# A recommender's first stage reordered: seven lookup rounds, weight sums after them, first loads on two queues

## The chip, the cores and the metric

The kernel runs on one core of a Trainium2 chip. The metric is device time in microseconds of one execution, the median of several runs. Before the change it is 692.49 us (three runs, 692.31 to 694.32).

## What is computed

For 512 samples, 39 embedding rows of 16 floats are looked up by index (tables of 1,000, 1,250, 12,500 or 125,000 rows). Three cross layers follow, then a small network on the sums and 16 dense features:

```
e = stack([tbl_f[ids[:, f]] for f in range(39)])     # 512 x 39 x 16
xk = e
for W in (f0, f1, f2):                               # each (F*G) x 128
    z = einsum('bfd,bgd->bfgd', e, xk).reshape(b, F * G, d)
    xk = einsum('bpd,pm->bmd', z, W)                 # 128 channels
    outs.append(xk)
h = concat([sum(concat(outs), -1), dense_ctx])       # 512 x 400
h = relu(h @ W_top1 + b_top1); h = relu(h @ W_top2 + b_top2); y = h @ W_top3
```

## The kernel before

Samples go in four chunks of 128, each chunk in four groups of 32 samples (`GROUPS` is 16); a group has 32 x 16 = 512 columns. The kernel has one hand-written program for each engine, and semaphores order them; each engine does its list in order.

Start of chunk 0. The 18 large tables are read by row with indirect transfers that GpSimd issues (`gather`). The 21 small ones (1,000 and 1,250 rows) are looked up by matmul: SP loads them as `small_tables`, an index is split in a row and a place in the row (`cut`), `spread_indices` brings the row number of each sample to all partitions, `make_one_hot` compares it with the partition's number, TensorE multiplies the one-hots by the table, and `pick` on VectorE masks the place and sums (`chosen`, `looked`). ScalarE copies the result into `e_next`. A table of 1,000 rows is 125 rows of 8, one of 1,250 is 79 rows of 16 (padded to 80), so a round takes four or two tables: 3 + 5 = 8 rounds. In between, after round `W0_AFTER`, VectorE adds the two halves of the first layer's weights (`w0_s`).

The weights f0 (`w0_s`) and f1 (`w1_raw`) are split in a high part in a shorter format (`w0h`, `w1h`, written by ScalarE) and a remainder (`w0l`, `w1l`, a subtraction on VectorE; the last 19 of W1's 39 blocks on GpSimd, L422), so that three matmuls in the short format make up one of full width.

Then the rows go through DRAM. `store_laps(queue, c, gi)` writes the rows of quarter gi of chunk c, transposed, to `et_dram` (two transfers, semaphore `et_stored[gi]`). SP loads them again for group G in shifted copies: `load_base` (the unshifted rows, L319, L320), `load_part` for tiles 0 to 1, 2 to 3 and 4 to 5 (L328, L330) and `load_left` (tile 6, L342, L343). VectorE multiplies base and shifted copies to pairs (`form_first_pairs`, L666), TensorE multiplies the pairs by W0 (L956), ScalarE and VectorE split the result in `x1h` (L499) and `x1l` (L694), and layer 2 can begin. Chunk 0's quarter 0 is stored by SP, quarters 1 to 3 by ScalarE: quarter 1 ahead of `store_ep`, quarters 2 and 3 behind `load_e`. `store_ep` and `load_e` send e through DRAM once more, as multipliers for layer 2 (`e_bd`).

Layer 2 of a group has 40 units of three matmuls (L851 to L853) in four banks. Units of even blocks are multiplied by e and added up on VectorE (`fma`, L718, L722), those of odd blocks on ScalarE (`scale`, L512) and added up by GpSimd in two half-groups of six steps (`add`, L439 to L446; a step is one add for each of two tiles). TensorE may do six units before it needs ScalarE's first. `join_x2(G - 1)` adds both sums on VectorE in slot 3 of group G (L737). Meanwhile the next group's pairs are formed: ScalarE copies the base to `base_ps` (`keep_base`, L487: for group 1 ahead of its layer-2 loop, for group G + 2 in slot 8 of group G). GpSimd also gathers the next chunks' rows: `EARLY` tables of chunk 1 ahead of its adds, the others between the steps of its adds, as `gather_plan` lays out: the rest of chunk 1 over the half-groups 0 to 4, at most ceil(rest / 5) in each, from step 0 on. When chunk 1 is gathered, SP stores its quarters in group 2 (`gi == 2`).

Of the kernel before, what the change touches and what calls it, by code (L numbers as in the profile page):

```python
# [18 lines left out]
COLS = TPG * P
# [3 lines left out]
KPT = P // F  # L23
FULL = 6
KT = FULL + 1
NK = F // 2 + 1
MAIN = KPT * F
SPARE = P - MAIN
# [4 lines left out]
PARTS = [(0, 2), (2, 4), (4, FULL)]  # L33
# [14 lines left out]
H1, H2 = 512, 256  # L48
ZT = 3
DENSE = 16  # L50
DMA_ENGINES = 16
SMALL_K = {1000: 8, 1250: 16}
W0_AFTER = 3
W1_CUT = 20 * M
EARLY = 22


OLD_G, NEW_G = 5, 32
# [86 lines left out]
def build(nc, ids, tables, w0a_d, w0b_d, f1, f2, wt1_d, wtd_d, wt2_d, bt2_d, wt3_d, dense_t, rank_d, small_d, small_ids,  # L145
          out):
    per_k, batches = lookup_plan([t.shape[0] for t in tables])
    small = sum(per_k.values(), [])
# [7 lines left out]
    with ctx:  # L156
# [24 lines left out]
        shifted = sb("shifted", [P, KT, COLS])  # L181
# [16 lines left out]
        w1_raw = gs[:].rearrange("p f b -> p (f b)")[:, 0:F * M]  # L198
# [30 lines left out]


        small_ids_in = sem("small_ids_in")
        rank_in, tables_in, cut_ok, cut_f32_ok = (sem(n) for n in ("rank_in", "tables_in", "cut_ok", "cut_f32_ok"))
        mask_ok = sem("mask_ok")
        spread = sem("spread")
        one_hot = sem("one_hot")
# [10 lines left out]
        et_stored = [sem(f"et_stored{gi}") for gi in range(GPC)]  # L246
# [19 lines left out]
        def store_laps(queue, c, gi):  # L266

            rows = e_next[BPG * gi:BPG * (gi + 1), c % 2]
            lap = et_dram[c, gi].rearrange("f (b d) -> b f d", d=D)
            queue.dma_start(lap[:, 0:F, :], rows).then_inc(et_stored[gi], 16)  # L270
            queue.dma_start(lap[:, F:LAPS, :], rows[:, 0:LAPS - F, :]).then_inc(et_stored[gi], 16)

        def store_ep(queue, c):

            queue.wait_ge(ep_ready, c + 1)
            if c >= 2:
                queue.wait_ge(eblk_in, 16 * SB8 * (c - 1))
                queue.wait_ge(e_in, 16 * (c - 1))
            queue.dma_start(e_dram[c % 2], ep[:].rearrange("p d f -> p (d f)")).then_inc(ep_stored, 16)

        def load_e(queue, c):
# [4 lines left out]
                queue.wait_ge(act_scaled, SCALED * GPC * (c - 1))  # L286
            queue.dma_start(e_bd[:, c % 2], e_dram[c % 2].rearrange("(q p) f -> p q f", p=P)).then_inc(e_in, 16)

        block = ctx.enter_context(nc.Block())


        @block.sync
        def _(sp):
# [2 lines left out]
            for k in per_k:  # L296
                sp.dma_start(idx_small[k], small_ids[k]).then_inc(small_ids_in, 16)
            for k in per_k:
                sp.dma_start(small_tables[k], small_d[k]).then_inc(tables_in, 16)
            sp.dma_start(w0_a, w0a_d).then_inc(w0_in, 16)  # L300
            sp.dma_start(w0_b, w0b_d).then_inc(w0_in, 16)
            sp.dma_start(w1_raw, f1).then_inc(w1_in, 16)
            sp.wait_ge(filled, 2)
            sp.dma_start(dense_sb[0:DENSE, :], dense_t).then_inc(dense_in, 16)

            def lap_rows(G, at, dims):

                lap = et_dram[G // GPC, G % GPC]
                return bass.AP(tensor=lap.tensor, offset=lap.offset + at * COLS,
                               ap=[[n * COLS, size] for n, size in dims[:-1]] + [[1, dims[-1] * COLS]])  # L310

            def load_base(G):

# [4 lines left out]
                    sp.wait_ge(base_kept, 2 * (G - 2) + 1)  # L318
                sp.dma_start(base[0:MAIN, :], lap_rows(G, 0, [(1, F), (0, KPT), 1])).then_inc(base_in, 16)  # L319
                sp.dma_start(base[MAIN:P, :], lap_rows(G, 0, [(1, SPARE), 1])).then_inc(base_in, 16)  # L320

            def load_part(G, h):

                t0, t1 = PARTS[h]
                sp.wait_ge(et_stored[G % GPC], 32 * (G // GPC + 1))
                if G > 0:
                    sp.wait_ge(pairs_ok, KT * (G - 1) + t1)
                sp.dma_start(shifted[0:MAIN, t0:t1, :].rearrange("p t n -> p (t n)"),  # L328
                             lap_rows(G, t0, [(1, F), (FULL, KPT), t1 - t0])).then_inc(shifted_in[h], 16)
                sp.dma_start(shifted[MAIN:P, t0:t1, :].rearrange("p t n -> p (t n)"),  # L330
                             lap_rows(G, FULL * KPT + t0, [(1, SPARE), t1 - t0])).then_inc(shifted_in[h], 16)

            def load_left(G):

# [25 lines left out]
            store_laps(sp, 0, 0)  # L360
            sp.wait_ge(eblk_zero, 1)
            load_base(0)
            for h in range(len(PARTS)):
                load_part(0, h)
            load_left(0)
            load_part(1, 0)
            load_part(1, 1)
            load_base(1)
            load_part(1, 2)
            load_left(1)  # L370

            sp.wait_ge(looked_up, len(batches))
# [6 lines left out]
            for G in range(GROUPS):  # L379
                c, gi = G // GPC, G % GPC  # L380
                if gi == 2 and c + 1 < CHUNKS:
                    sp.wait_ge(gathered[(c + 1) % 2], gathers(c + 1))
                    for n in range(GPC):
                        store_laps(sp, c + 1, n)
                if G + 2 < GROUPS:
                    load_base(G + 2)
                    for h in range(len(PARTS)):
                        load_part(G + 2, h)
                    load_left(G + 2)
                if gi == 0:  # L390
                    load_eblk(c)
                if gi == 2 and c + 1 < CHUNKS:
                    store_ep(sp, c + 1)
                    load_e(sp, c + 1)
# [6 lines left out]
        def _(pool):  # L401
# [16 lines left out]
            for f in others:  # L418
                gather(0, f)

            pool.wait_ge(w1h_ok, 2)
            nc.gpsimd.tensor_tensor(w1l[:, W1_CUT:], w1_raw[:, W1_CUT:], w1h[:, W1_CUT:].bitcast(F32),  # L422
                                    ALU.subtract).then_inc(w1l_ok, 1)
            for f in range(EARLY):
                gather(1, f)

# [37 lines left out]
        def _(act):  # L464
# [1 line left out]
            zero = rank[:, 0:1]  # L466
            zeros = bass.AP(tensor=zero.tensor, offset=zero.offset, ap=[list(zero.ap[0]), [0, QS * SB8 * FG]])
            nc.scalar.copy(eblk[:].rearrange("p q n -> p (q n)"), zeros).then_inc(eblk_zero, 1)
            act.wait_ge(w1_in, 16)
            nc.scalar.copy(w1h[:, 0:W1_CUT], w1_raw[:, 0:W1_CUT]).then_inc(w1h_ok, 1)  # L470
            act.wait_ge(w0_sum, 1)
            nc.scalar.copy(w0h[:], w0_s).then_inc(w0h_ok, 1)
            nc.scalar.copy(w1h[:, W1_CUT:], w1_raw[:, W1_CUT:]).then_inc(w1h_ok, 1)

            def keep_pair_hi(G, t):

# [63 lines left out]
                    nc.scalar.copy(e_next[:, 0, f, :], looked[:, n * D:(n + 1) * D]).then_inc(looked_kept, 1)  # L540


            act.wait_ge(looked_kept, len(small))
            act.wait_ge(filled, 2)
            keep_ep(0)
            store_laps(act, 0, 1)
            store_ep(act, 0)
            act.wait_ge(w0mix_ok, 1)
            restored = slice(2 * LEFT // 32 * 32, 2 * LEFT)
            nc.scalar.copy(w0h[restored, FULL * M:], w0_s[restored, FULL * M:]).then_inc(w0h_ok, 1)  # L550
            load_e(act, 0)
            store_laps(act, 0, 2)
            store_laps(act, 0, 3)
            keep_x1_hi(0)
            keep_base(1)

# [36 lines left out]
        def _(dve):  # L593
# [2 lines left out]

            dve.wait_ge(small_ids_in, 16 * len(per_k))
            for k in per_k:
                nc.vector.tensor_scalar(cut[k][0].bitcast(I32), idx_small[k], k.bit_length() - 1, None,
                                        ALU.arith_shift_right).then_inc(cut_ok, 1)  # L600
                nc.vector.tensor_scalar(cut[k][1].bitcast(I32), idx_small[k], k - 1, None,
                                        ALU.bitwise_and).then_inc(cut_ok, 1)
            for n, k in enumerate(per_k):
                dve.wait_ge(cut_ok, 2 * n + 2)
                nc.vector.tensor_copy(cut[k][2], cut[k][0].bitcast(I32)).then_inc(cut_f32_ok, 1)
# [42 lines left out]
            for b in range(len(batches)):  # L648
                pick(b)
                if b + 2 < len(batches):  # L650
                    make_one_hot(b + 2)
                if b == W0_AFTER:
                    dve.wait_ge(w0_in, 32)
                    nc.vector.tensor_tensor(w0_s, w0_a, w0_b, ALU.add).then_inc(w0_sum, 1)

            def form_first_pairs(t):

# [94 lines left out]
            def keep_y(c):  # L752
# [2 lines left out]
                                        ALU.mult).then_inc(y_kept, 1)  # L755


            dve.wait_ge(w0h_ok, 1)
            nc.vector.tensor_tensor(w0l[:], w0_s[:, 0:FULL * M], w0h[:, 0:FULL * M].bitcast(F32),
                                    ALU.subtract).then_inc(w0l_ok, 1)  # L760
            mixed = slice(2 * LEFT // 32 * 32, R6)
            nc.vector.tensor_tensor(w0h[mixed, FULL * M:], w0_s[mixed, FULL * M:], w0h[mixed, FULL * M:].bitcast(F32),
                                    ALU.subtract).then_inc(w0mix_ok, 1)
            dve.wait_ge(w1h_ok, 1)
            nc.vector.tensor_tensor(w1l[:, 0:W1_CUT], w1_raw[:, 0:W1_CUT], w1h[:, 0:W1_CUT].bitcast(F32),
                                    ALU.subtract).then_inc(w1l_ok, 1)
            for t in range(KT):
                form_first_pairs(t)
            keep_x1_lo(0)
# [49 lines left out]
        def _(pe):  # L819
# [113 lines left out]
            pe.wait_ge(cut_f32_ok, 2 * len(per_k))  # L933
            spread_indices(0)
            spread_indices(1)
            pe.wait_ge(tables_in, 16 * len(per_k))
            for b, (k, first_f, fs) in enumerate(batches):
                pe.wait_ge(one_hot, b + 1)
                if b >= 2:
                    pe.wait_ge(masked, b - 1)  # L940
                parts = small_d[k].shape[0]
                for i in range(len(fs)):
                    n = first_f + i
                    mm = nc.tensor.matmul(l2_ps[:, 2 + b % 2, i * k * D:(i + 1) * k * D],  # L944
                                          one_hots[b % 2][0:parts, i * P:(i + 1) * P],
                                          small_tables[k][:, n * k * D:(n + 1) * k * D], start=True, stop=True)
# [125 lines left out]
```

## Time and profile before

| | us |
|---|---|
| median of three runs | 692.49 |
| the profiled execution: time / span from first to last instruction | 695.78 / 694.0 |
| TensorE matmuls busy (share of the span) | 641.9 (92%) |
| VectorE / GpSimd / ScalarE busy | 563.6 / 538.0 / 484.1 |
| first layer-2 matmul starts | 56.55 |
| chain that ended last: TensorE / VectorE | 74% / 16% |

Times inside the execution count from the start of the span. An engine's idle time stands with what ended it, as `[6.60 <-DVE xd L722]`. PE is TensorE, DVE VectorE, ACT ScalarE, POOL GpSimd; SPq and ACTq are the instructions by which SP and ScalarE issue transfers.

### The profile page before, as it was taken

To read this page: it belongs to the slowest core of one execution; us is meant where nothing else is said; L and a number is where in the kernel's file an instruction comes from. 1 tells how busy PE (TensorE), PEld (TensorE's weight loads), DVE (VectorE), ACT (ScalarE), POOL (GpSimd) and SP (SyncE) were. 2 spreads that over 40 slices of the span, in tenths; PEclk is the share of its full clock that TensorE was granted. 3 is DMA by queue.
4 is the path that set the end of the run, shared out by engine and by line. 5 is a ranking of instruction groups with operands and counts; after the bars stand their busy time and mean duration, and the time that the engine had idled before them with its cause. 6 is when DMAs were issued, how large, how long until landed. Compare 5 with 4: busy or idle time off the path is not lost.

```text
span 694.0 us, 11242 instructions
## 1 busy us (share of the span) xinstructions
PE 641.9 (92%) x2951; PEld 514.2 (74%) x2951; DVE 563.6 (81%) x1541; ACT 484.1 (70%) x1530; POOL 538.0 (78%) x523
## 2 busy tenths in 40 slices
PE   5539999969999999999999999999999999999977
PEld 5316877757777878887777878887777888887757
DVE  3937999989889798898789898899789898987440
ACT  3505888749887776768887776768887776767750
POOL 6878999949989997979889997976577666757540
PEclk9759999989999999999999999999999999999978
DMA  8297832143221231035311231035311221000000
GB/s 272 43 203 202 274 83 80 23 127 85 73 66 65 69 91 52 13 48 160 100 53 64 75 86 54 11 51 157 95 54 61 76 80 58 3 2 0 1 2 0
DMA packets 70931, 53.93 MB, mean 78 GB/s; under 512 B 55201, under 2 KB 57361, under 8 KB 70530
## 3 DMA queue, kind: packets, MB, share of 16 engines
q1 hardware_dynamic: 58482, 51.07, 25.3%
q0 software_dynamic: 4320, 1.11, 1.7%
q10 hardware_dynamic: 8064, 1.02, 1.1%
q8 instruction: 23, 0.38, 0.2%
q14 instruction: 42, 0.34, 0.2%
HBM read 49.90 MB, written 3.28 MB: 77 GB/s over the span
## 4 chain that ended last, share of the span: by engine, by line
PE 74%; DVE 16%; issue 5%; DMA 3%; ACT 1%; SPq 1%; DVEq 0%
PE l_ps L851 18%; PE l_ps L853 17%; PE l_ps L852 17%; DVE xd L722 9%; PE l_ps L864 5%; PE l_ps L872 5%; PE l_ps L829 2%; PE l_ps L830 2%; PE l_ps L831 2%; DVE xd L737 2%; DVE pl L688 2%; PE l_ps L956 1%; DMA w<-in_small 1%; PE l_ps L905 1%; PE l_ps L944 1%
## 5 line engine op out<-in xcount | busy, mean ns | idle before, releaser
L512 ACT ACTIVATE scaled<-l_ps,e_bd 128x128 f32<-128x128 f32 x1280 | 347.6, 384 | 98.4 <-PE l_ps L853 95.7
L722 DVE SCALAR_TENSOR_TENSOR xd<-l_ps,e_bd,xd 128x128 f32<-128x128 f32 x1152 | 330.5, 343 | 67.2 <-PE l_ps L853 62.4
L439 POOL TENSOR_TENSOR scaled<-scaled 128x512 f32<-128x512 f32 x192 | 246.1, 1305 | 89.2 <-ACT scaled L512 88.6
L851 PE MATMUL l_ps<-w1h,x1h 128*128 128x512 f32 (+1 forms) x640 | 281.0, 439 | 16.0 <-DVE xd L722 14.5
L853 PE MATMUL l_ps<-w1h,x1l 128*128 128x512 f32 (+1 forms) x640 | 249.9, 390 | 0.0
L852 PE MATMUL l_ps<-w1l,x1h 128*128 128x512 f32 (+1 forms) x640 | 249.8, 390 | 0.0
L851 PEld LDWEIGHTS l_ps<-w1h,x1h 128*128 128x128 f32 x640 | 121.1, 189 | 55.5 <-DVE xd L722 25.0
L413 POOL DMA_INDIRECT e_next<-in_tbl,idx_all x135 | 134.0, 993 | 28.2 <-issue 15.2
L853 PEld LDWEIGHTS l_ps<-w1h,x1l 128*128 128x128 f32 x640 | 120.6, 188 | 26.0
L852 PEld LDWEIGHTS l_ps<-w1l,x1h 128*128 128x128 f32 x640 | 121.4, 190 | 20.5
L441 POOL TENSOR_TENSOR scaled<-scaled 128x512 f32<-128x512 f32 x63 | 79.8, 1291 | 11.4 <-ACT scaled L512 10.8
L481 ACT CAST ph<-pair_ps 128x512 fp32r<-128x512 f32 (+1 forms) x105 | 67.0, 638 | 20.4 <-DVE pair_ps L680 19.8
L680 DVE TENSOR_TENSOR pair_ps<-base_ps,shifted 128x512 f32<-128x512 f32 (+1 forms) x105 | 73.2, 698 | 3.1
L872 PEld LDWEIGHTS l_ps<-gs,w 128*128 128x128 f32 x312 | 54.8, 198 | 10.0
L522 ACT COPY gs<-l_ps 128x320 f32<-128x320 f32 x62 | 47.2, 762 | 21.0 <-PE l_ps L864 21.0
L688 DVE TENSOR_TENSOR pl<-pair_ps,ph 128x512 fp32r<-128x512 f32 x90 | 61.0, 678 | 0.0
L872 PE MATMUL l_ps<-gs,w 128*128 128x128 f32 x312 | 55.6, 282 | 0.0
L864 PE MATMUL l_ps<-eblk,xd 128*128 128x320 f32 x124 | 45.3, 449 | 4.4 <-DVE xd L730 3.4
L443 POOL TENSOR_TENSOR scaled<-scaled 128x256 f32<-128x256 f32 x63 | 46.1, 757 | 0.4
L829 PE MATMUL l_ps<-ph,w0h 128*128 128x512 f32 x90 | 36.7, 408 | 0.0
L831 PE MATMUL l_ps<-ph,w0l 128*128 128x512 f32 x90 | 35.7, 397 | 0.0
L830 PE MATMUL l_ps<-pl,w0h 128*128 128x512 f32 x90 | 35.6, 396 | 0.0
(80 smaller groups left out, 410.9 us busy)
## 6 DMA issues: line engine op xcount, KB each, us to landing
shifted<-et_dram SPq DMA_DIRECT2D x48, 468.0 KB
base<-et_dram SPq DMA_DIRECT2D x16, 234.0 KB
base<-et_dram SPq DMA_DIRECT2D x92, 40.0 KB
shifted<-et_dram SPq DMA_DIRECT2D x92, 40.0 KB
gs<-in_f SPq DMA_DIRECT2D x1, 2496.0 KB, 15.2
w<-in_f SPq DMA_DIRECT2D x1, 2496.0 KB, 9.3
e_next<-in_tbl,idx_all POOLq DMA_INDIRECT x135
shifted<-et_dram SPq DMA_DIRECT2D x48, 44.0 KB
```

What stands on the lines that cost most here:

```text
L413: nc.gpsimd.indirect_dma_start(out=e_next[:, c % 2, f, :], out_offset=None, in_=tables[f], in_offset=bass.IndirectOffsetOnAxis(ap=idx_all[ ...
L439: nc.gpsimd.tensor_tensor(s[step + 1], s[step], s[step + 1], ALU.add).then_inc(pool_added, 1)
L441: nc.gpsimd.tensor_tensor(s[3], s[3], s[4], ALU.add).then_inc(pool_added, 1)
L512: last = nc.scalar.activation(scaled[:, 2 * ja + tt, i * M:(i + 1) * M], l2_ps[:, 2 + tt, i * M:(i + 1) * M], ACT.Copy, scale=e[:, FOFF[j] ...
L680: nc.vector.tensor_tensor(pair_ps[0:r, :], base_ps[0:r, :], shifted[0:r, t, :], ALU.mult).then_inc(pairs_ok, 1)
L688: nc.vector.tensor_tensor(to[0:r, n % 2, :], pair_ps[0:r, :], ph[0:r, n % 2, :].bitcast(F32), ALU.subtract).then_inc(pair_lo, 1)
L722: nc.vector.scalar_tensor_tensor(out=acc, in0=y, scalar=e_col, in1=acc, op0=ALU.mult, op1=ALU.add).then_inc(fma_done, 1)
L851: nc.tensor.matmul(y, xh, w1h[:, rows], start=True, stop=False)
L852: nc.tensor.matmul(y, xh, w1l[:, rows], start=False, stop=False)
L853: nc.tensor.matmul(y, xl, w1h[:, rows], start=False, stop=True).then_inc(y_ready, 1)
L864: nc.tensor.matmul(bank[:, 0:SB8 * FG], xd[:, q // TPG, q % TPG, :], eblk[:, q, :], start=True, stop=True).then_inc(g_done, 1)
L872: mm = nc.tensor.matmul(l3_ps[:, 0:P], w2[:, f, :], gs[:, f, :], start=(f == 0), stop=(f == F - 1))
```

## The change

- Tables of 1,250 rows are laid out as 128 rows of 10 instead of 80 of 16: three in a round, so 3 + 4 = 7 rounds. The row is the index's low seven bits, the place the rest, for both sizes. TensorE waits for each size's tables apart.
- The sum of the W0 halves stands behind the lookups on VectorE. ScalarE's copies to `w1h` stand behind its copies of the looked-up rows, `w0h` behind its first loads and `store_ep`. All of `w1l` is computed by VectorE.
- Group 0's rows: SP issues base, part 1 and leftovers, ScalarE parts 0 and 2 as soon as quarter 0 is stored, then `store_ep`. ScalarE stores quarters 1, 2 and 3 behind `load_e`.
- `EARLY` is 20 instead of 22.

```diff
-SMALL_K = {1000: 8, 1250: 16}
-W0_AFTER = 3
+SMALL_K = {1000: 8, 1250: 10}
+LO_SHIFT = 7
-EARLY = 22
+EARLY = 20
...
+        table_in = {k: sem(f"table_in{k}") for k in per_k}
...
+        def load_part(queue, G, h):
...
             sp.wait_ge(eblk_zero, 1)
             load_base(0)
-            for h in range(len(PARTS)):
-                load_part(0, h)
+            load_part(sp, 0, 1)
             load_left(0)
-            load_part(1, 0)
-            load_part(1, 1)
+            load_part(sp, 1, 0)
+            load_part(sp, 1, 1)
             load_base(1)
-            load_part(1, 2)
+            load_part(sp, 1, 2)
             load_left(1)
...
-            pool.wait_ge(w1h_ok, 2)
-            nc.gpsimd.tensor_tensor(w1l[:, W1_CUT:], w1_raw[:, W1_CUT:], w1h[:, W1_CUT:].bitcast(F32),
-                                    ALU.subtract).then_inc(w1l_ok, 1)
...
-            act.wait_ge(w1_in, 16)
-            nc.scalar.copy(w1h[:, 0:W1_CUT], w1_raw[:, 0:W1_CUT]).then_inc(w1h_ok, 1)
-            act.wait_ge(w0_sum, 1)
-            nc.scalar.copy(w0h[:], w0_s).then_inc(w0h_ok, 1)
-            nc.scalar.copy(w1h[:, W1_CUT:], w1_raw[:, W1_CUT:]).then_inc(w1h_ok, 1)
...
+            act.wait_ge(w1_in, 16)
+            nc.scalar.copy(w1h[:, 0:W1_CUT], w1_raw[:, 0:W1_CUT]).then_inc(w1h_ok, 1)
+            nc.scalar.copy(w1h[:, W1_CUT:], w1_raw[:, W1_CUT:]).then_inc(w1h_ok, 1)
             act.wait_ge(looked_kept, len(small))
             act.wait_ge(filled, 2)
             keep_ep(0)
-            store_laps(act, 0, 1)
+            load_part(act, 0, 0)
+            load_part(act, 0, 2)
             store_ep(act, 0)
+            act.wait_ge(w0_sum, 1)
+            nc.scalar.copy(w0h[:], w0_s).then_inc(w0h_ok, 1)
             act.wait_ge(w0mix_ok, 1)
             restored = slice(2 * LEFT // 32 * 32, 2 * LEFT)
             nc.scalar.copy(w0h[restored, FULL * M:], w0_s[restored, FULL * M:]).then_inc(w0h_ok, 1)
             load_e(act, 0)
-            store_laps(act, 0, 2)
-            store_laps(act, 0, 3)
+            for gi in range(1, GPC):
+                store_laps(act, 0, gi)
             keep_x1_hi(0)
             keep_base(1)
...
-                if b == W0_AFTER:
-                    dve.wait_ge(w0_in, 32)
-                    nc.vector.tensor_tensor(w0_s, w0_a, w0_b, ALU.add).then_inc(w0_sum, 1)
...
+            dve.wait_ge(w0_in, 32)
+            nc.vector.tensor_tensor(w0_s, w0_a, w0_b, ALU.add).then_inc(w0_sum, 1)
+            for n, cut_at in enumerate((slice(0, W1_CUT), slice(W1_CUT, F * M))):
+                dve.wait_ge(w1h_ok, n + 1)
+                nc.vector.tensor_tensor(w1l[:, cut_at], w1_raw[:, cut_at], w1h[:, cut_at].bitcast(F32),
+                                        ALU.subtract).then_inc(w1l_ok, 1)
             dve.wait_ge(w0h_ok, 1)
             nc.vector.tensor_tensor(w0l[:], w0_s[:, 0:FULL * M], w0h[:, 0:FULL * M].bitcast(F32),
                                     ALU.subtract).then_inc(w0l_ok, 1)
...
-            pe.wait_ge(tables_in, 16 * len(per_k))
             for b, (k, first_f, fs) in enumerate(batches):
+                if first_f == 0:
+                    pe.wait_ge(table_in[k], 16)
```

## Rows read from the trace of the kernel before

**Rows 1.** Windows: stretch, busy us (count) by engine, granted clock, DMA share, GB/s.
```profile
120.00:694.00 574.00, 551.48 (x2585) 445.54 (x2583) 472.78 (x1317) 418.04 (x1333) 436.74 (x424) 0.98 0.22 59
...
146.00:148.00 2.00, 2.00 (x6) 1.52 (x6) 1.01 (x2) 0.58 (x1) 0.00 (x0) 0.50 0.74 242
```

**Rows 2.** Chain of waits, 0 to 90 us: start, us, what.
```profile
3.22 8.33 DMA w<-in_small
...
22.50 1.08 DVE scaled L654
...
32.38 3.75 DMA et_dram<-e_next
...
45.83 9.25 PE l_ps L956 x14
...
56.55 0.47 PE l_ps L851
```

**Rows 3.** Timeline of VectorE, 0 to 85 us: start, us, instruction, [idle before].
```profile
23.50 0.68 DVE L636 TENSOR_TENSOR xp<-l_ps,base 128x512 f32<-128x512 f32 x1
...
25.54 0.67 DVE L636 TENSOR_TENSOR xp<-l_ps,base 128x512 f32<-128x512 f32 x1
...
33.33 2.83 DVE L765 TENSOR_TENSOR w1l<-gs,w1h 128x2560 fp32r<-128x2560 f32 x1
```

**Rows 4.** Timeline of GpSimd, 0 to 85 us.
```profile
24.70 0.94 POOL L413 DMA_INDIRECT e_next<-in_tbl,idx_all  x1 [0.30 <-issue]
...
34.11 2.86 POOL L413 DMA_INDIRECT e_next<-in_tbl,idx_all  x1 [0.30 <-issue]
...
63.10 2.54 POOL L439 TENSOR_TENSOR scaled<-scaled 128x512 f32<-128x512 f32 x2 [0.78 <-ACT scaled L512]
```

**Rows 5.** Timeline of SP's queue: the first stores of chunks 0 and 1.
```profile
31.99 0.34 SPq L270 DMA_DIRECT2D et_dram<-e_next  x1
...
136.51 0.33 SPq L270 DMA_DIRECT2D et_dram<-e_next  x1
```

**Rows 6.** Timeline of ScalarE: base_ps for group 1, x1h of groups 1 to 3.
```profile
58.80 0.59 ACT L487 COPY base_ps<-base 128x512 f32<-128x512 f32 x1 [3.12 <-DMA base<-et_dram]
...
84.71 0.59 ACT L499 CAST x1h<-l_ps 128x512 fp32r<-128x512 f32 x1 [0.16 <-PE l_ps L834]
...
118.10 0.59 ACT L499 CAST x1h<-l_ps 128x512 fp32r<-128x512 f32 x1 [0.16 <-PE l_ps L834]
...
159.61 0.59 ACT L499 CAST x1h<-l_ps 128x512 fp32r<-128x512 f32 x1 [0.16 <-PE l_ps L834]
```

**Rows 7.** DMA issues, 0 to 100 and 136.8 to 137 us: KB, us to landing.
```profile
w<-in_small SPq DMA_DIRECT2D x1, 704.0 KB, 5.2
...
et_dram<-e_next ACTq DMA_DIRECT2D x3, 78.0 KB, 11.0
...
et_dram<-e_next SPq DMA_DIRECT2D x1, 42.0 KB, 2.5
```

**Rows 8.** Timeline of VectorE: the joins of groups 0, 1 and 4.
```profile
102.75 1.44 DVE L737 TENSOR_TENSOR xd<-xd,xp 128x512 f32<-128x512 f32 x1
...
136.12 7.13 DVE L737 TENSOR_TENSOR xd<-xd,xp 128x512 f32<-128x512 f32 x1
...
255.73 2.97 DVE L737 TENSOR_TENSOR xd<-xd,xp 128x512 f32<-128x512 f32 x1
```

**Rows 9.** Timeline of GpSimd beside the last two joins of Rows 8.
```profile
134.22 0.95 POOL L413 DMA_INDIRECT e_next<-in_tbl,idx_all  x1 [0.16 <-POOL scaled L439]
135.19 4.99 POOL L439 TENSOR_TENSOR scaled<-scaled 128x512 f32<-128x512 f32 x4
140.15 2.47 POOL L441 TENSOR_TENSOR scaled<-scaled 128x512 f32<-128x512 f32 x2
...
255.60 2.54 POOL L439 TENSOR_TENSOR scaled<-scaled 128x512 f32<-128x512 f32 x2
```

**Rows 10.** Timeline of TensorE, 136 to 152 us: the first matmul after the join.
```profile
145.12 0.80 PE L851 MATMUL l_ps<-w1h,x1h 128*128 128x512 f32 x1 [6.60 <-DVE xd L722]
```

More of the change, by code:

```diff
@@ L50 @@
 DENSE = 16
-DMA_ENGINES = 16
-SMALL_K = {1000: 8, 1250: 16}
-W0_AFTER = 3
+SMALL_K = {1000: 8, 1250: 10}
+LO_SHIFT = 7
 W1_CUT = 20 * M
-EARLY = 22
+EARLY = 20
 OLD_G, NEW_G = 5, 32
@@ L231, in build @@
         small_ids_in = sem("small_ids_in")
-        rank_in, tables_in, cut_ok, cut_f32_ok = (sem(n) for n in ("rank_in", "tables_in", "cut_ok", "cut_f32_ok"))
+        rank_in, cut_ok, cut_f32_ok = (sem(n) for n in ("rank_in", "cut_ok", "cut_f32_ok"))
+        table_in = {k: sem(f"table_in{k}") for k in per_k}
         mask_ok = sem("mask_ok")
@@ L287, in load_e, with lap_rows @@
             queue.dma_start(e_bd[:, c % 2], e_dram[c % 2].rearrange("(q p) f -> p q f", p=P)).then_inc(e_in, 16)
+        def lap_rows(G, at, dims):
+            lap = et_dram[G // GPC, G % GPC]
+            return bass.AP(tensor=lap.tensor, offset=lap.offset + at * COLS,
+                           ap=[[n * COLS, size] for n, size in dims[:-1]] + [[1, dims[-1] * COLS]])
+        def load_part(queue, G, h):
+            t0, t1 = PARTS[h]
+            queue.wait_ge(et_stored[G % GPC], 32 * (G // GPC + 1))
+            if G > 0:
+                queue.wait_ge(pairs_ok, KT * (G - 1) + t1)
+            queue.dma_start(shifted[0:MAIN, t0:t1, :].rearrange("p t n -> p (t n)"),
+                         lap_rows(G, t0, [(1, F), (FULL, KPT), t1 - t0])).then_inc(shifted_in[h], 16)
+            queue.dma_start(shifted[MAIN:P, t0:t1, :].rearrange("p t n -> p (t n)"),
+                         lap_rows(G, FULL * KPT + t0, [(1, SPARE), t1 - t0])).then_inc(shifted_in[h], 16)
         block = ctx.enter_context(nc.Block())
@@ L298, in _ @@
             for k in per_k:
-                sp.dma_start(small_tables[k], small_d[k]).then_inc(tables_in, 16)
+                sp.dma_start(small_tables[k], small_d[k]).then_inc(table_in[k], 16)
             sp.dma_start(w0_a, w0a_d).then_inc(w0_in, 16)
@@ L304, in _ @@
             sp.dma_start(dense_sb[0:DENSE, :], dense_t).then_inc(dense_in, 16)
[L306 to L310, printed above, removed]
             def load_base(G):
@@ L320, in load_base @@
                 sp.dma_start(base[MAIN:P, :], lap_rows(G, 0, [(1, SPARE), 1])).then_inc(base_in, 16)
[L322 to L331, printed above, removed]
             def load_left(G):
@@ L387, in _ @@
                     for h in range(len(PARTS)):
-                        load_part(G + 2, h)
+                        load_part(sp, G + 2, h)
                     load_left(G + 2)
@@ L598, in _ @@
             for k in per_k:
-                nc.vector.tensor_scalar(cut[k][0].bitcast(I32), idx_small[k], k.bit_length() - 1, None,
+                nc.vector.tensor_scalar(cut[k][0].bitcast(I32), idx_small[k], P - 1, None,
+                                        ALU.bitwise_and).then_inc(cut_ok, 1)
+                nc.vector.tensor_scalar(cut[k][1].bitcast(I32), idx_small[k], LO_SHIFT, None,
                                         ALU.arith_shift_right).then_inc(cut_ok, 1)
-                nc.vector.tensor_scalar(cut[k][1].bitcast(I32), idx_small[k], k - 1, None,
-                                        ALU.bitwise_and).then_inc(cut_ok, 1)
             for n, k in enumerate(per_k):
@@ L763, in _ @@
                                     ALU.subtract).then_inc(w0mix_ok, 1)
-            dve.wait_ge(w1h_ok, 1)
-            nc.vector.tensor_tensor(w1l[:, 0:W1_CUT], w1_raw[:, 0:W1_CUT], w1h[:, 0:W1_CUT].bitcast(F32),
-                                    ALU.subtract).then_inc(w1l_ok, 1)
             for t in range(KT):
@@ L1054 @@
     for k, fs in per_k.items():
-        parts = -(-arrays[f"tbl_{fs[0]}"].shape[0] // (k * DMA_ENGINES)) * DMA_ENGINES
-        small = np.zeros((parts * k, len(fs), D), arrays[f"tbl_{fs[0]}"].dtype)
+        small = np.zeros((k * P, len(fs), D), arrays[f"tbl_{fs[0]}"].dtype)
         for i, f in enumerate(fs):
@@ L1060 @@
         arrays[f"small{k}"] = np.ascontiguousarray(
-            small.reshape(parts, k, len(fs), D).transpose(0, 2, 1, 3)).reshape(parts, len(fs) * k * D)
+            small.reshape(k, P, len(fs), D).transpose(1, 2, 0, 3)).reshape(P, len(fs) * k * D)
     nc = _bacc.Bacc("TRN2", target_bir_lowering=False, num_devices=1)
```

## The prediction

> **What bounds the kernel now.** I read the windows by stage first. From 120 us to the end TensorE is busy 551.5 of 574 us [rows 1]: in the long part only what makes TensorE wait, or run at its lower clock, can be won. The chain of waits is read next, from 0 to 90 us: it runs through the lookups, the first store to et_dram, the first loads and the first layer's matmuls, and the first layer-2 matmul starts at 56.55 [rows 2]. All edits lie ahead of that point, so I followed each engine's timeline there [rows 3 to 6], and the landing times of the transfers [rows 7]. Then I looked for a disturbance later on: the distance between two x1h copies is one group. It is 33.4 us for group 1 (84.71 to 118.10) and 41.5 us for group 2 (118.10 to 159.61) [rows 6]. In group 2 one VectorE add, the join of L737, takes 7.13 us where the one before took 1.44 [rows 8], and TensorE waits 6.60 us for what is queued behind it [rows 10]. One edit, EARLY, reaches into that group.
>
> **The change, part by part.**
>
> Lookups. One round costs 2.04 us (the step from 23.50 to 25.54) [rows 3], and the W0 sum that sat between two rounds 1.08 [rows 2]; both leave the lookups. The first lookup waited for both tables, the second of which landed at 3.22 + 8.33 = 11.55 [rows 2]; now it waits for the 704 KB one, issued ahead of it and landing 5.2 after its issue [rows 7], so by 3.22 + 5.2 = 8.4 at the latest: up to 3.1 us more. The lookups, which let the first store go at 31.99 [rows 5], end by 31.99 - 2.04 - 1.08 - 3.1 = 25.8; without the table's part at 28.9. The new round of three tables of 10 rows is 480 wide for 512, and the second table has the same bytes: no term for either.
>
> What is late next: the store waits for GpSimd's 18 gathers too. The last starts at 24.70 and takes 0.94 [rows 4]. How long after a gather a store can go shows at chunk 1: its last gather ends at 134.22 + 0.95 = 135.17 [rows 9], the store is issued at 136.51 [rows 5], so 1.34. The store goes at 25.64 + 1.34 = 27.0, 5.0 earlier; if the tables bring nothing, at 28.9.
>
> First store. Before, it ran beside ScalarE's store of the second quarter and landed at 32.38 + 3.75 = 36.13 [rows 2], 4.1 after 31.99. Now it is alone, as at 136.51, where the second of a pair of stores lands 2.5 after its issue [rows 7], some 2.9 after the first's. So 29.9 for 36.13; at the old price 31.1.
>
> First loads. Base, parts 0 to 2 and the leftovers are 256 + 3 x 512 + 160 KB, and ScalarE's queue adds the 320 KB store of ep behind parts 0 and 2: 2272 KB, 2.33 MB. Two such parts in flight moved 242 GB/s [rows 1]: 9.6 us, and about 2.2 until first bytes land (estimate from the 2.5 us of a 42 KB store [rows 7]). Part 0 shares the engines with base and some of part 1, about 1.05 MB: 29.9 + 2.2 + 4.3 = 36.4. VectorE also needs its weights: W1's remainder is 2432/2560 of 2.83 = 2.7 us more [rows 3], and all of it, the W0 sum, and the W0 remainder fit between 26 and about 36, the last because w0h on ScalarE stands behind four load issues and the ep store. So TensorE starts the first layer near 37.1 for 45.83. With the same 9.25 us [rows 2] layer 2 could start 8.7 us earlier, at 47.9. If w0h were late by x, this path would be late by x; it has slack, as follows.
>
> Second group's rows. This is where I expect the last wait. ScalarE now stores quarters 1 to 3 behind the load of e, which waits for the ep store: 29.9 + 2.2 + 9.6 = 41.7. The first of them lands some 4.1 later (0.4 for the load's issue, 2.9 as above, less than a us behind 320 KB of e): 45.8. With the old landing of 11.0 for ScalarE's stores [rows 7] it would be 53; alone, 44.5. SP then loads parts 0 and 1 of group 1 and its base: 1280 KB, 1.31 MB, 5.4 us at 242 GB/s, 2.2 for the first bytes, and 1 us that I allow for quarters 2 and 3 in between: 54.4. ScalarE copies base to base_ps (0.59), ahead of all scaling in its program: done at 55.0 for 58.80 + 0.59 = 59.39 [rows 6], where it already waited 3.12 us for base. That is 4.4 earlier, and TensorE, which by then has done the six units it may do, goes on 0.4 sooner after it. The opening brings 4.8 us, not 8.7; bounds 0 (landing 11.0 again) and 8.7 (TensorE's path last).
>
> Early gathers. GpSimd loses 5.4 us of W1 remainder and two gathers ahead of layer 2, and pays for VectorE's: a gather took 2.86 us while VectorE ran L765 [rows 4], so about 5 us for two such remainders and the smaller ones. 20 gathers of 1.25 from 25.9 and 5 make 56; its first add needs ScalarE's first scaled blocks, which came 63.10 - 59.39 = 3.7 after base_ps [rows 4, 6], so at 58.7 now. It hides; without that cover each us late is a us of GpSimd's lag.
>
> Two gathers moved into group 2. With 22 early, 17 are left for five half-groups, four each, and the fifth (group 2's first half) has one, behind the first step of adds: at 134.22 [rows 9]. After it the adds run from 135.19 for 4.99 us and on at 140.15 for 2.47, to 142.62, without a gather [rows 9]; the join started at 136.12 and ended at 143.25 [rows 8], 0.63 after the stretch. At 255.73 it is the same with a short stretch: adds from 255.60 for 2.54, a gather behind them, the join done at 258.70, 0.56 after [rows 8, 9]. So a join waits for GpSimd's whole stretch of adds. With EARLY at 20 that half-group has three gathers, behind steps 0, 1 and 2. GpSimd and VectorE stand to each other as before, since both follow layer 2, so the stretch ends after two adds, at 135.19 + 2.5 = 137.7, and the join takes 2.2 us. Group 2 then costs 33.4 + (2.2 - 1.44) = 34.2 for 41.5: 7.3 us, which holds the clock's part too (0.50 in 146 to 148 [rows 1], its level of 1.2 GHz). The bounds are a join without a wait, some 0.6 (8.9 us), and no gain. GpSimd no longer idles after a stall, so group 3's join may meet a stretch of two adds like that of 2.97 us: I take off 1.0. The last gather of chunk 1 ends 7.3 us later in the group; the stores behind it and the base of group 4 come just as ScalarE asks for it: no term, a us at most.
>
> The Trainium skill has a rule for this (SBUF — State Buffer, section "Who interferes with whom"): a VectorE instruction with two SBUF inputs and a GpSimd one that reads SBUF exclude each other, and whichever issues first holds the port for one whole instruction. By that the join would wait for a single add of 1.25 us. The row of 7.13 us shows a wait over six, so the measurement goes further than the rule. If the rule is the whole of it, something else made the 7.13, and it stays: the first rival.
>
> **Sum.** Own span 694.0 - 4.8 - 7.3 + 1.0 = 682.9; with the 1.78 us around it 684.7 for 695.78. The profiled execution was 3.3 us over the median of 692.49, so on the median's scale 692.49 - 11.1 = 681.4.
>
> **Rivals.**
> 1. The join in group 2 stays long, because the stretch is not what holds it, or because the shift lets it meet another long stretch. For: 7.13 stands alone among the three. Against: both ends fit to 0.1 us. Only the opening counts: 692.5 - 4.8 = 687.7. Chance 0.20.
> 2. The quarter's rows come early enough and TensorE's path is last: 692.5 - 8.7 - 6.3 = 677.5. For: the lone store's 2.5 us. Against: base must still follow two parts in one queue. 0.15.
> 3. TensorE's wait of some 3.5 us after its sixth unit (from 52 to 55.6) costs the clock, as the wait of 6.60 did. Its price there is 8.1 - (7.13 - 1.44) = 2.4: 683.8. 0.08.
> 4. Slower: the quarters' stores starve. Six of them now stand in ScalarE's one queue where four did, beside SP's loads; 11.0 x 6/4 = 16.5 us (estimate from [rows 7]) from 42.1 makes 58.6 for 45.8, 12.8 later; all behind it shifts by as much, and 681.4 + 12.8 = 694.2. It decides from a landing 15 us after the issue, where the 11.1 are gone. 0.07, of which 0.04 slower by more than 0.3% and 0.03 about even.
>
> My forecast has 0.50. A measurement of this kernel can tell some 0.3% (2.1 us) from no change. Forecast and rivals 1 to 3 are all beyond it on the fast side, 0.93; 0.03 within, 0.04 slower. The range from 676 to 688.5 takes in rivals 1 to 3 with a us of margin and leaves rival 4 and the longer joins out.
>
> **What would show it.** The first store near 27.0, landing near 30; first-layer matmuls from 37; ScalarE's L487 copy waiting for base and ending near 55 (rival 2: no wait there, rival 4: past 60); TensorE's pause of some 3.5 us ahead of it; the L737 of group 2 at about 2 us, and 34 us between the second and third of the later x1h copies. I am wrong if lookups still end after the gathers, if the stores behind the load of e land later than 50, or if group 2 keeps 41 us.

## The result and the profile after

The changed kernel takes 687.06 us (median of four runs, 685.99 to 687.96) against 693.12 (692.31 to 694.32) for the kernel before on the same chip: a ratio of 0.9905, 95% interval 0.9886 to 0.9924. It is 6.1 us faster where 11.1 were forecast, and lies inside the stated range of 676 to 688.5. The profiled execution took 687.64, with a span of 685.8 for 694.0.

The groups first, as in [rows 6]. Timeline of ScalarE after: L490 is the copy to x1h of groups 0 to 3, L478 the copy to base_ps for group 1.
```profile
51.79 0.59 ACT L490 CAST x1h<-l_ps 128x512 fp32r<-128x512 f32 x1 [13.13 <-PE l_ps L954]
...
58.80 0.59 ACT L478 COPY base_ps<-base 128x512 f32<-128x512 f32 x1 [6.42 <-DMA base<-et_dram]
...
84.44 0.59 ACT L490 CAST x1h<-l_ps 128x512 fp32r<-128x512 f32 x1 [0.15 <-PE l_ps L831]
...
117.87 0.59 ACT L490 CAST x1h<-l_ps 128x512 fp32r<-128x512 f32 x1 [0.16 <-PE l_ps L831]
...
152.08 0.59 ACT L490 CAST x1h<-l_ps 128x512 fp32r<-128x512 f32 x1 [0.15 <-PE l_ps L831]
```
The copy of group 1 comes 0.3 us earlier than before (84.44 for 84.71): the opening gave almost nothing. Group 1 takes 33.4 as it did, group 2 34.2 (117.87 to 152.08) for 41.5. From there on the lead of 7.5 us shrinks a little, to 6.9 at the last such copy (616.09 for 622.97), and the tail behind it is 1.3 shorter. So the spans differ by 0.3 + 7.3 - 0.7 + 1.3 = 8.2, with 0.04 lost in group 1.

The joins, as in [rows 8], stand in the timeline of VectorE after, behind its weight sums in the opening (L753, L756).
```profile
21.89 1.08 DVE L753 TENSOR_TENSOR scaled<-scaled 128x896 f32<-128x896 f32 x1
...
24.47 5.43 DVE L756 TENSOR_TENSOR w1l<-gs,w1h 128x2560 fp32r<-128x2560 f32 x2 [1.50 <-ACT w1h L535]
...
102.47 1.46 DVE L731 TENSOR_TENSOR xd<-xd,xp 128x512 f32<-128x512 f32 x1
...
135.89 2.24 DVE L731 TENSOR_TENSOR xd<-xd,xp 128x512 f32<-128x512 f32 x1
...
171.81 0.92 DVE L731 TENSOR_TENSOR xd<-xd,xp 128x512 f32<-128x512 f32 x1
```
Beside them GpSimd's gathers (L412) and adds (L435), which answer to [rows 4, 9]:
```profile
22.05 1.75 POOL L412 DMA_INDIRECT e_next<-in_tbl,idx_all  x1 [0.30 <-issue]
...
25.35 2.77 POOL L412 DMA_INDIRECT e_next<-in_tbl,idx_all  x1 [0.30 <-issue]
...
63.10 2.55 POOL L435 TENSOR_TENSOR scaled<-scaled 128x512 f32<-128x512 f32 x2 [7.44 <-ACT scaled L503]
...
134.04 0.96 POOL L412 DMA_INDIRECT e_next<-in_tbl,idx_all  x1 [0.16 <-POOL scaled L435]
135.03 2.54 POOL L435 TENSOR_TENSOR scaled<-scaled 128x512 f32<-128x512 f32 x2
137.73 1.24 POOL L412 DMA_INDIRECT e_next<-in_tbl,idx_all  x1 [0.16 <-POOL scaled L435]
```
Read the two timelines by their ends. The join of group 2 ends at 135.89 + 2.24 = 138.13, which is 0.56 behind the two adds (135.03 + 2.54 = 137.57). In the opening the gather of 25.35 began while L756 ran and took 2.77 us where 0.95 is usual.

The chain of waits, 0 to 60 us, answers to [rows 2] (start, us, what):
```profile
25.35 4.13 DMA e_next<-in_tbl,idx_all
29.50 0.34 SPq L270
29.88 2.40 DMA et_dram<-e_next
...
35.67 9.40 DMA e_dram<-ep
...
46.96 3.20 DMA et_dram<-e_next
50.18 0.81 SPq L301
...
54.04 4.73 DMA base<-et_dram
```
This is the last wait that the prediction named, through the second quarter's store, and not TensorE's path. It no longer begins with the lookups but with a gather, and three of its links are longer than forecast (see the section on why the prediction was right).

TensorE after, first matmuls behind a wait (as [rows 10] and the last of [rows 2]):
```profile
39.68 3.75 PE L954 MATMUL l_ps<-xd,scaled 128*128 128x512 f32 x4 [19.55 <-DVE xd L660]
...
53.24 0.47 PE L848 MATMUL l_ps<-w1h,x1h 128*128 128x512 f32 x1 [1.49 <-DVE x1l L688]
...
60.51 0.50 PE L848 MATMUL l_ps<-w1h,x1h 128*128 128x512 f32 x1 [2.74 <-ACT scaled L503]
...
140.00 0.50 PE L848 MATMUL l_ps<-w1h,x1h 128*128 128x512 f32 x1 [1.70 <-DVE xd L716]
```
Layer 2 starts 3.3 us earlier (53.24 for 56.55) and then waits 2.74 us for ScalarE, whose base_ps came at 58.80, to the hundredth where it had been. So base_ps now comes last; before, TensorE went from its sixth unit to the next without a pause. The wait of 6.60 in group 2 is one of 1.70.

Windows after (columns as in [rows 1]) and transfers (as [rows 7]):
```profile
56.00:60.00 4.00, 1.77 (x8) 1.02 (x6) 1.25 (x4) 1.20 (x4) 0.00 (x0) 1.00 0.81 228
60.00:64.00 4.00, 3.42 (x15) 2.72 (x16) 3.90 (x13) 4.00 (x16) 0.90 (x1) 1.00 0.21 62
120.00:686.00 566.00, 548.15 (x2584) 442.40 (x2582) 467.55 (x1317) 418.90 (x1333) 439.03 (x426) 0.99 0.23 60
```
```profile
et_dram<-e_next ACTq DMA_DIRECT2D x3, 78.0 KB, 4.1
et_dram<-e_next ACTq DMA_DIRECT2D x3, 42.0 KB, 3.2
```
From 120 us TensorE is idle 17.9 us for 22.5. ScalarE's stores land 4.1 us after their issue for 11.0.

### The profile page after: what moved, and what is told of

The parts are those of the page before. It is cut to its first block, busy times and chain, and to the rows that moved or that the text cites. A ratio compares the mean times of both kernels' runs of the same rounds, so it can differ in the third digit from the quotient of the medians.

```text
span 685.8 us, 11236 instructions
## 1 busy us (share of the span) xinstructions
PE 634.8 (93%) x2951; PEld 507.6 (74%) x2951; DVE 557.6 (81%) x1539; ACT 485.6 (71%) x1530; POOL 535.5 (78%) x522
## 3 DMA queue, kind: packets, MB, share of 16 engines
HBM read 49.90 MB, written 3.28 MB: 78 GB/s over the span
## 4 chain that ended last, share of the span: by engine, by line
PE 72%; DVE 11%; POOL 6%; issue 5%; DMA 4%; ACT 2%; ACTq 1%; SPq 1%; DVEq 0%; POOLq 0%
PE l_ps L848 18%; PE l_ps L850 17%; PE l_ps L849 17%; DVE xd L716 7%; PE l_ps L861 5%; PE l_ps L869 5%; POOL e_next L412 3%; PE l_ps L826 2%; PE l_ps L827 2%; PE l_ps L828 2%; POOL scaled L435 2%; ACT scaled L503 2%; DVE xd L731 1%; DMA e_dram<-ep 1%; DVE pl L682 1%
## 5 line engine op out<-in xcount | busy, mean ns | idle before, releaser
L435 POOL TENSOR_TENSOR scaled<-scaled 128x512 f32<-128x512 f32 x192 | 246.4, 1307 | 86.4 <-ACT scaled L503 85.7
L412 POOL DMA_INDIRECT e_next<-in_tbl,idx_all x135 | 136.9, 1014 | 28.0 <-issue 15.4
```

The costliest lines, as they stand in the source:

```text
L412: nc.gpsimd.indirect_dma_start(out=e_next[:, c % 2, f, :], out_offset=None, in_=tables[f], in_offset=bass.IndirectOffsetOnAxis(ap=idx_all[ ...
L435: nc.gpsimd.tensor_tensor(s[step + 1], s[step], s[step + 1], ALU.add).then_inc(pool_added, 1)
```

## The experiments

The theory after the result: (A) GpSimd's uncut stretch of adds held the join, and the place of one gather is worth all that was won; (B) the opening's gain was lost on the way to group 1's base, in the held gathers and in quarter 1's store. Rivals: the gain comes from the opening or the lookups; the join was held for one instruction only; TensorE's path is last. Each run stands beside executions of the kernel before (medians 693.97 to 694.33), and the ratio is to those.

**One constant alone.** In the kernel before, `-EARLY = 22`, `+EARLY = 20`.

> The kernel before with one constant changed: 20 gathers of chunk 1 ahead of layer 2 instead of 22. Theory A (the gain of the change sits in group 2, where a gather now ends GpSimd's stretch of adds, and the rest of the change gives about nothing): the join in group 2 takes about 2.2 us, group 2 costs 34 us for 41.5, the time falls by 6 to 7 us to about 686. Theory B (the gain comes from the reordered opening): less than 1 us from 693. If both halves matter alike: about 690.

688.81 (687.24 to 691.57), ratio 0.9914 [0.9888, 0.994]. Its join in group 2, from VectorE's timeline:
```profile
136.35 2.23 DVE L737 TENSOR_TENSOR xd<-xd,xp 128x512 f32<-128x512 f32 x1
```
The group takes 34.2. The constant alone gives nearly the whole effect of the change (0.9914 beside 0.9905).

**The change without it.** In the changed kernel, `-EARLY = 20`, `+EARLY = 22`.

> The changed kernel with 22 gathers ahead of layer 2 as before. Theory A: the join in group 2 goes back to about 7 us, group 2 to 41 us, the time to 692 to 694, no different from before. Theory B: stays at 686 to 688. Alike: about 690.

692.38 (689.51 to 698.35), ratio 0.9973 [0.9951, 0.9996]. Rows of its timelines of VectorE, ScalarE and TensorE:
```profile
135.20 7.13 DVE L731 TENSOR_TENSOR xd<-xd,xp 128x512 f32<-128x512 f32 x1
...
57.24 0.59 ACT L478 COPY base_ps<-base 128x512 f32<-128x512 f32 x1 [9.12 <-DMA base<-et_dram]
...
58.95 0.79 PE L848 MATMUL l_ps<-w1h,x1h 128*128 128x512 f32 x1 [2.81 <-ACT scaled L503]
59.55 0.63 PE L849 MATMUL l_ps<-w1l,x1h 128*128 128x512 f32 x1
```
and of its windows:
```profile
48.00:55.00 7.00, 6.00 (x14) 4.78 (x15) 3.73 (x10) 0.13 (x1) 5.17 (x7) 0.51 0.87 196
55.00:58.00 3.00, 1.14 (x5) 0.57 (x4) 0.14 (x1) 0.76 (x2) 1.74 (x2) 1.00 0.84 225
58.00:62.00 4.00, 3.05 (x8) 2.46 (x9) 3.90 (x11) 3.63 (x14) 0.14 (x1) 0.57 0.30 76
```
The 7.13 is back to the hundredth. Everything else in the change together is worth about 0.3%. In this execution the first store went at 27.43, two us earlier than after, and base_ps came at 57.24; yet TensorE waits again, and its matmuls take 0.63 for 0.39, behind the pause at a granted clock of 0.57, as ahead of it at 0.51. That is mostly the level of 1.2 GHz, half of 2.4 and called the half level below. Group 2 takes 40.4 here, 1.1 less than in the profile before with the same join; there the half level lasted longer (0.50 from 146 to 150 for 0.73 from 145 to 149).

**The place of a gather, not the number.** Kernel before with 22 early gathers; half-group 4's one gather stands behind the second step of adds instead of the first.
```diff
+            step = i % n + (c == 1 and i // n == 4)
-            plan.setdefault((phases[i // n], i % n), []).append(x)
+            plan.setdefault((phases[i // n], step), []).append(x)
```


> The kernel before, still 22 early gathers and one in group 2's first half; that one gather stands behind the second step of adds instead of the first. It tells whether the place of a gather or their number decides. Theory A (a join waits until GpSimd's stretch of adds ends, and a gather ends it): the stretch ends about 137 instead of 142.6, the join takes 1 to 2.5 us for 7.13, time about 686. Rival (the number of gathers, or GpSimd's lag behind VectorE, sets the join): the join stays near 7 us and the time at 693. By the rule of one add at a time it would also stay.

685.12 (684.0 to 686.15), ratio 0.9854 [0.9831, 0.9878]. Its timelines of GpSimd and VectorE:
```profile
131.41 5.06 POOL L440 TENSOR_TENSOR scaled<-scaled 128x512 f32<-128x512 f32 x4
136.62 1.23 POOL L414 DMA_INDIRECT e_next<-in_tbl,idx_all  x1 [0.16 <-POOL scaled L440]
...
136.00 1.01 DVE L738 TENSOR_TENSOR xd<-xd,xp 128x512 f32<-128x512 f32 x1
```
The number of adds and gathers is the same. The stretch now ends at 136.47 (131.41 + 5.06) and the join at 137.01, 0.54 behind it. Group 2 takes 33.0. One moved index gives more than the whole change.

**Quarter 1 stored early.** In the changed kernel SP stores quarter 1 right behind quarter 0, and ScalarE only 2 and 3.
```diff
             store_laps(sp, 0, 0)
+            store_laps(sp, 0, 1)
...
-            for gi in range(1, GPC):
+            for gi in range(2, GPC):
```


> The changed kernel, but SP stores quarter 1 of chunk 0 right behind quarter 0, and ScalarE stores only quarters 2 and 3 behind the load of e. Theory A (the opening is held by quarter 1's late rows: its landing at 50.2, base for group 1 at 58.8): the base of group 1 is copied by about 53 with little or no wait, TensorE's pause after its sixth unit goes, and since layer 2's own start (53.2) and the fma path are then last, the time falls by 2.5 to 3.5 us below the changed kernel, to about 684. Cost if the extra 1,920 small packets delay the first loads: up to 1.3 us of that. Rival (something else, as the weights or VectorE, holds layer 2): less than 1 us.

686.86 (684.91 to 690.14), ratio 0.9872 [0.9848, 0.9897]: the interval overlaps that of after (0.9886 to 0.9924), so the gain that was expected does not show in the median. The timeline of ScalarE is from an execution of 690.14 us; two of the five took 684.9 and 685.0, near the 684 expected:
```profile
46.92 3.28 ACTq L271 DMA_DIRECT2D et_dram<-e_next  x1
50.23 0.96 ACTq L270 DMA_DIRECT2D et_dram<-e_next  x1
51.22 3.24 ACTq L271 DMA_DIRECT2D et_dram<-e_next  x1
54.51 0.59 ACT L491 CAST x1h<-l_ps 128x512 fp32r<-128x512 f32 x1 [15.74 <-issue]
55.12 0.59 ACT L479 COPY base_ps<-base 128x512 f32<-128x512 f32 x1
```
Base is no longer waited for, as theory B has it. But issues of 3.3 us, with group 1's loads now beside them, hold ScalarE until 54.51, while the first layer's matmuls ended at 49.3. TensorE then waits 6.63 us and has a granted clock of 0.50 from 53 to 59. In this execution the wait had only moved, into ScalarE's own queue; whether the others were spared it is not shown.

**VectorE's sums behind the gathers.** In the changed kernel `+dve.wait_ge(gathered[0], gathers(0))` ahead of the W0 sum.

> The changed kernel, but VectorE waits for chunk 0's gathers before it sums W0 and computes W1's remainders. Theory (those VectorE operations hold up GpSimd's 16th and 18th gather, 1.75 and 2.77 us for 0.95, and so the first store, issued at 29.5 where 27.0 was forecast): the two gathers take 0.95 each, the first store goes at about 27.0, all of the opening comes 2.5 us earlier, base for group 1 is copied at 56.3, and the time falls by 2 to 2.5 us below the changed kernel. Rival (the first store waits for something else, or the opening has slack): the store stays later than 29, or the time does not move.

685.33 (683.99 to 687.3), ratio 0.9872 [0.9848, 0.9896], an interval that just overlaps that of after; the profiled execution took 687.3. Gathers ahead of the store take 0.95 each and it goes at 27.07, as forecast. Its timelines of ScalarE and TensorE:
```profile
55.61 0.59 ACT L478 COPY base_ps<-base 128x512 f32<-128x512 f32 x1 [8.38 <-DMA base<-et_dram]
...
57.33 0.79 PE L849 MATMUL l_ps<-w1h,x1h 128*128 128x512 f32 x1 [4.68 <-ACT scaled L503]
57.91 0.63 PE L850 MATMUL l_ps<-w1l,x1h 128*128 128x512 f32 x1
```
and of ScalarE again:
```profile
83.64 0.59 ACT L490 CAST x1h<-l_ps 128x512 fp32r<-128x512 f32 x1 [0.15 <-PE l_ps L832]
```
base_ps comes 3.2 us earlier than after, but group 1's x1h only 0.8 (83.64): the longer pause was followed by the half level until about 63.3. From base_ps to that x1h took 28.0 us for 25.6 after, so the half level cost 2.4.

**All of the quarters' stores on SP.** Quarter 1 as in the run that stores it early, and quarters 2 and 3 on SP too.
```diff
             load_left(1)
+            for gi in (2, 3):
+                store_laps(sp, 0, gi)
...
-            for gi in range(1, GPC):
-                store_laps(act, 0, gi)
```


> The changed kernel with ScalarE's three late stores taken off its queue: SP stores quarter 1 behind quarter 0 and quarters 2 and 3 behind the leftovers of group 1. Theory (in the changed kernel the opening is held by quarter 1's late rows; with quarter 1 early, as tried before, by ScalarE's x1h copy, which stands behind the issue of the remaining stores until 54.5, though the first layer's matmuls end at 49.3): x1h is copied at about 49.5, base for group 1 needs no wait, layer 2 starts at about 51 without a pause and at the full clock, group 1's x1h comes at about 80.5 for 84.4, time 3 to 4 us below the changed kernel, about 682.5. Rival (the loads themselves are the limit): x1h later than 51.5 or a wait for base, time within 1 us of the changed kernel.

681.5 (680.39 to 682.2), ratio 0.9814 [0.9788, 0.984]: faster than both kernels, with an interval apart from that of after (0.9886 to 0.9924). ScalarE's timeline:
```profile
45.75 0.59 ACT L493 CAST x1h<-l_ps 128x512 fp32r<-128x512 f32 x1 [9.31 <-PE l_ps L955]
50.10 0.59 ACT L481 COPY base_ps<-base 128x512 f32<-128x512 f32 x1 [3.76 <-DMA base<-et_dram]
...
76.77 0.59 ACT L493 CAST x1h<-l_ps 128x512 fp32r<-128x512 f32 x1 [0.15 <-PE l_ps L832]
```
Both paths are early, x1h by 9.3 and base_ps by 8.7 us against before, and TensorE works without a pause from 47.20 on, at the half level until 50.9 only. Group 1's x1h is 7.9 us earlier. About 2.1 of that come from an early first store (27.28): the last experiment has the same opening with the first store at 29.43, and there group 1's x1h comes at 78.87, still 5.8 earlier than before. The opening's gain was there to be had.

**That and the late sums together.**

> Both of the two edits before it: ScalarE's late stores on SP, and VectorE's weight work behind the gathers. If they add up: first store 27.0, x1h at about 47, layer 2 at 48.5, time about 680 (5.5 to 6.5 below the changed kernel). If the weight work, now from 27 to 33.5 on VectorE, comes onto the path: no better than the stores alone.

681.02 (680.1 to 686.01), ratio 0.983 [0.9794, 0.9865]: no further gain. The first store went at 26.97, but with the stores alone it had gone at 27.28 in the execution profiled, and base_ps came at 51.35 here for 50.10.

**The same with `EARLY` 22 and the gather behind the second step.**

> As the one before, with 22 early gathers and the single gather of group 2's first half behind the second step of adds. From the run of the kernel before with that one edit (group 2 at 33.0 against 34.2, group 3 at 39.2 against 39.7): 1.5 us less than the kernel with both edits, about 678.5. Against it: two more gathers ahead of layer 2 end about 2.5 us later, at about 58, and GpSimd's first add, which ScalarE's blocks allow at about 55, comes late by 2 to 3 us; then the joins meet other stretches, and it is no better or up to 3 us worse.

681.75 (680.46 to 683.99), ratio 0.9827 [0.9802, 0.9853]: no better, as the expectation's second case has it. Group 2 falls to 32.6 and its join to 0.68, but the join of group 1 takes 3.62, and that group 37.2: the likely cause, not tried by itself, is that two more gathers ahead of layer 2 make GpSimd late once layer 2 starts early.

**Eight rounds.** In the changed kernel `-SMALL_K = {1000: 8, 1250: 10}`, `+SMALL_K = {1000: 8, 1250: 16}`.

> The changed kernel with tables of 1,250 rows laid out as rows of 16 places again: two tables in a round, eight rounds. Theory (the lookups end about 4 us before the gathers, so their seventh and eighth round are worth nothing): the lookups end about 24 for 21.9, the first store goes no later than in the changed kernel (29.5 in its profile, 27.4 in another execution of the same opening); since W1's remainder then starts about 26.5, behind the 18th gather, the store goes at about 27.3 every time; time the same as the changed kernel or up to 1.5 us less. Rival (the lookups are on the path): the store 2 us later, time 689.

686.23 (685.99 to 687.22), ratio 0.9886 [0.9866, 0.9906], not slower than after. The lookups end at 26.1 for 22.0; VectorE's sums start later, the last gather is not held, and the first store goes at 27.12. The saved round only let VectorE get in the gathers' way. Yet group 1's x1h comes at 84.62, no earlier than after: TensorE waits 4.60 us for ScalarE's first blocks and has a granted 0.50 from 60 to 64.

**Stores on SP, and group 2's three gathers behind steps 1, 2 and 3** (the edit of the plan shown above, in the run with all stores on SP).

> The changed kernel with the late stores on SP, and the three gathers of group 2's first half one step later, behind steps 1, 2 and 3. Theory (a join waits to the end of GpSimd's stretch of adds): the stretch at the join is steps 0 and 1, which end 1.3 us earlier than step 1 ends now, so the join takes about 1 us for 2.2, group 2 costs 33 for 34.1, time 1 us less than with the stores alone, about 680.5; that is at the edge of what can be told from the times, the join itself can be read from the profile. If a gather's delay to step 3 makes chunk 1's rows late: a wait of ScalarE for the base of group 4, and no gain.

683.85 (682.69 to 686.99), ratio 0.9856 [0.983, 0.9883]: no gain, and probably a loss beside the stores alone (0.9788 to 0.984). Group 2 falls to 32.9, group 3 rises from 40.2 to 43.6. ScalarE's timeline, then the windows:
```profile
78.87 0.59 ACT L494 CAST x1h<-l_ps 128x512 fp32r<-128x512 f32 x1 [0.16 <-PE l_ps L833]
...
149.33 0.59 ACT L482 COPY base_ps<-base 128x512 f32<-128x512 f32 x1 [3.49 <-DMA base<-et_dram]
```
```profile
151.00:155.00 4.00, 3.96 (x10) 2.98 (x11) 0.00 (x0) 4.00 (x13) 3.76 (x4) 0.57 0.76 230
```
The last gather of chunk 1 is later, so is base of group 4, and ScalarE waits 3.49 us for it where it waited 0.89 with the stores alone. The prediction had set this term at nothing for the change itself, and there it held (0.26 us). This run's opening also drew the late first store (29.43).

## Why the prediction was right in direction and short in size

The time lies within the range, but near its slow end, and nearest to rival 1's 687.7. That nearness is chance: rival 1 has the opening bring 4.8 us and group 2 nothing, and the runs show the reverse, 0.3 and 7.3. The step that failed is "Second group's rows": the opening was to bring 4.8 us and brought 0.3. Point by point:

- **Lookups.** Started at 8.29 (8.4 at the latest forecast), ended 3.8 us earlier than forecast, at 22.0. That brought nothing by itself: the gathers were last, as said, and with eight rounds the time is the same. It did harm: VectorE's sums stand behind the lookups and began at 21.89, with two gathers still to go.
- **First store.** 29.50 for 27.0. The 1.34 from the last gather's end held (28.12 to 29.50). The gathers did not: two of those ahead of the store ran beside VectorE's sums, 1.75 and 2.77 for 0.95. The prediction priced that hold, from the 2.86 of [rows 4], for the gathers behind the store alone, since by its sum the lookups ended at 25.8 and the gathers at 25.64. Cost: 2.5 us, shown twice. With the sums held back the store goes at 27.07; with eight rounds, where the lookups do end near 26, at 27.12.
- **First store's landing.** 2.8 us, forecast 2.9.
- **Loads and ep's store.** 12.8 us for 11.8 (32.3 to 45.07).
- **Quarter 1.** From there to SP's next load 5.1 us for 4.1; base landed and was copied 8.6 us later, as forecast. The three excesses, 2.5 + 1.0 + 1.0, less 0.1 at the landing, are the 4.4 that base_ps was to gain.
- **TensorE's path.** It was late too, but not last: first layer from 39.68 for 37.1, and 12.1 us long with a wait for a pair inside, for 9.25. Layer 2 started at 53.24, not 47.9, so with base in time this path would have given 3.3 us, not 8.7.
- **Pause at no cost.** The sum lets TensorE pause some 3.5 us and keep its clock. Where the first store did go at 27.07, base_ps came at 55.61, 3.2 ahead of before, and group 1's x1h only 1.1 ahead (83.64 for 84.71). The pause's half level cost the 2.4 that rival 3 had priced. So the earlier store alone would not have brought the 4.8.
- **Early gathers.** Ended at 55.66 (56 forecast) and hid: the first add waits 7.44 for ScalarE.
- **Group 2.** Join 2.24 and group 34.2 for 2.2 and 34.2: the step and its size were right, and three runs show its cause (one constant alone, the change without it, one gather moved).
- **Later.** 0.7 was given back for the 1.0 taken off, though not where the prediction put it: group 3's join took 0.92. The tail's 1.3 was not forecast. It is not explained: the tail's granted clock is 0.95 for 0.92, and that was not tried by itself.

The forecast of the span misses by 2.9, that of the median by 5.7: the profiled execution before stood 2.7 above its median and the one after 0.6, and the median of three runs 0.6 below that of four. Of the extra time of the execution before, 1.1 may lie in group 2 (41.5 for 40.4 with the same join); the rest stays open.

Rival 1 falls with the join of 2.24. The Trainium skill (SBUF — State Buffer, "Who interferes with whom") says that whichever of the two engines issues first keeps the ports that they share for its whole instruction. The trace goes further: the join of 7.13 waited through six adds and that of 2.24 through two, and they ended 0.63 and 0.56 behind the last of them. The 1.01 cannot tell the two apart: only the end of one add lay ahead of that join. Rival 2 falls: ScalarE waited 6.42 us for base. Rival 3 did not happen after (a pause of 2.74, granted clock 1.00 from 56 to 64), but it did with base earlier and x1h earlier still (2.81 with `EARLY` 22, 4.68 with the late sums, 4.60 with eight rounds) and with x1h later (6.63): its chance of 0.08 looks too low. A pause's length alone doesn't decide: 2.81 was followed by the half level in the run that had stood at it until shortly before (0.51 from 48 to 55). Rival 4 falls: the stores landed in 4.1 and 3.2 us, not 16.5.

## What to carry to other kernels

Look at what one engine's uncut run of instructions holds up on another: where a single gather stood was worth 8.5 us of one group here (41.5 to 33.0), more than the whole rearranged opening. When work is moved ahead of a wait, price what it does to everything that the wait depends on (here the gathers in front of the store), and forecast every path to the next stage, since an earlier one gains nothing until the others are early too. Transfers that a compute engine issues can hold its compute: two issues on ScalarE took over 3.2 us each here, and with the stores on SP, which computes nothing in this kernel, the time was 681.5.

## What was not expected of the hardware

- A gather's issue on GpSimd took 0.95 us, and 1.75 to 2.77 where a VectorE sum or difference of two SBUF tiles had begun before it. Both held gathers ahead of the store ended some 0.8 to 0.9 behind the end of the VectorE instruction they had met (estimate, from 21.89 + 1.08, and from 24.47 and half of 5.43). Which of the two began first decided 2 us of the first store (29.50 and 29.43, or 27.43 and 27.28); that differed between executions with the same opening.
- A join on VectorE waited through six GpSimd adds (7.13 us), not one. Why back-to-back adds don't let it in was not shown, only that it gets in where a gather stands between them.
- One issue of a store on ScalarE took 0.55 to 1.41 us after, and up to 3.28 with SP's loads of group 1 beside it; the copy behind two such issues waited 5 us past the end of its matmuls. The kernel before had already shown it, with 7.01 us beside loads of SP, where nothing waited behind it (timeline of ScalarE before):
```profile
43.09 7.01 ACTq L271 DMA_DIRECT2D et_dram<-e_next  x1
```
That SP's loads are the cause was not tried by itself.
